# Heads attention: rotation products and two normalisations issued on GpSimd, the copy of the value rows on ScalarE

**Trace summary.** The page is one execution under the profiler, slowest core; times in us unless marked ns, Lnnn a source line. Parts: engine busy times, 40 slices in busy tenths (PEclk is TensorE's granted clock), DMA queues, the critical chain, the costliest instruction groups (busy, mean ns, idle before and its releaser), DMA issues. The chain is left out here.

```text
span 1314.9 us, 19379 instructions
## 1 busy us (share of the span) xinstructions
PE 892.0 (68%) x5056; PEld 505.6 (38%) x5057; DVE 806.4 (61%) x2194; ACT 570.8 (43%) x1029; POOL 415.2 (32%) x484
## 2 busy tenths in 40 slices
PE   2320999422557789888889878871999625659957
PEld 1220888301122233333333333230788413336634
DVE  4654555542948688889797868235555345647745
ACT  0001555620026565555555656641555213425446
POOL 3776100260312213434231303234500177411123
PEclk9999999755669898989898989775899857879979
DMA  2241322226161616262524341000322223211123
GB/s 78 70 146 34 105 86 81 73 60 109 41 107 43 105 46 111 67 105 70 95 68 81 77 63 34 13 26 28 96 82 80 81 63 86 65 49 49 40 87 114
DMA packets 116294, 95.73 MB, mean 73 GB/s; under 512 B 12720, under 2 KB 103984, under 8 KB 114144
## 3 DMA queue, kind: packets, MB, share of 16 engines
q1 hardware_dynamic: 106992, 76.32, 24.4%
q0 software_dynamic: 9232, 18.57, 5.7%
HBM read 54.47 MB, written 40.11 MB: 72 GB/s over the span
## 5 line engine op out<-in xcount | busy, mean ns | idle before, releaser
L1139 DVE TENSOR_REDUCE heads_row_max<-heads_ring_ps 128x2 f32<-128x1024 f32 x256 | 307.1, 1218 | 113.3 <-PE heads_ring_ps L951 85.7
L1075 ACT ACTIVATE heads_prob<-heads_ring_ps 128x1024 f32<-128x1024 f32 x256 | 260.8, 1024 | 227.3 <-PE heads_ring_ps L932 223.2
L951 PE MATMUL heads_ring_ps<-heads_kx,heads_qx 64*128 64x512 f32 x512 | 130.5, 511 | 75.4 <-DMA heads_qx<-heads_kx 63.4
L932 PE MATMUL heads_ring_ps<-heads_qx,heads_kx 64*128 64x512 f32 x512 | 118.7, 468 | 62.9 <-DVE heads_row_max L1139 48.6
L920 PE MATMUL heads_value_ps<-heads_prob,heads_vx 128*32 128x512 f32 x1024 | 146.5, 646 | 8.9 <-ACT heads_prob L1075 8.7
L951 PEld LDWEIGHTS heads_ring_ps<-heads_kx,heads_qx 64*128 64x128 f32 x512 | 50.8, 197 | 207.6 <-issue 157.5
L1811 POOL DMA_INDIRECT heads_result<-moe_a_sorted_y,heads_place x64 | 61.6, 962 | 130.7 <-DVE heads_place L1799 112.3
L1811 POOL DMA_INDIRECT ffn_a_result<-moe_b_sorted_y,ffn_a_place x64 | 63.0, 984 | 117.0 <-DVE ffn_a_place L1799 98.4
L932 PEld LDWEIGHTS heads_ring_ps<-heads_qx,heads_kx 64*128 64x128 f32 x512 | 50.1, 196 | 115.3 <-DVE heads_row_max L1139 80.0
L1290 POOL DMA_INDIRECT moe_b_sorted_x<-route_xn,route_at_now x64 | 66.0, 1031 | 89.8 <-DVE route_at_now L1407 60.0
L1290 POOL DMA_INDIRECT moe_a_sorted_x<-route_xn,route_at_now x64 | 66.5, 1039 | 32.8 <-issue 18.1
(11 more groups left out here) (330 smaller groups left out, 1945.7 us busy)
## 6 DMA issues: line engine op xcount, KB each, us to landing
heads_qx<-heads_spilled SPq DMA_DIRECT2D x64, 128.0 KB, 4.3
heads_kx<-heads_spilled SPq DMA_DIRECT2D x64, 128.0 KB, 6.3
heads_spilled<-heads_hi SPq DMA_DIRECT2D x24, 256.0 KB
moe_a_expert_x<-moe_a_sorted_x SPq DMA_DIRECT2D x72, 64.0 KB, 1.8
moe_a_sorted_y<-moe_a_expert_y SPq DMA_DIRECT2D x36, 128.0 KB, 1.9
moe_b_expert_x<-moe_b_sorted_x SPq DMA_DIRECT2D x72, 64.0 KB, 1.8
moe_b_sorted_y<-moe_b_expert_y SPq DMA_DIRECT2D x36, 128.0 KB, 1.9
heads_spilled<-heads_lo SPq DMA_DIRECT2D x16, 256.0 KB
```

The costliest lines, as they stand in the source:

```text
L932: last = nc.tensor.matmul(ring_ps[score_turn(at, n) % 3][:, low, :], rows(kx[at.par], head)[:, c * P:(c + 1) * P], rows(qx[at.par], head), ...
L951: last = nc.tensor.matmul(ring_ps[max_turn(at, n) % 3][:, low, :], rows(qx[at.par], head)[:, tile * P:(tile + 1) * P], rows(kx[at.par], he ...
L1075: nc.scalar.activation(prob[n % 4][:], ring_ps[score_turn(now, n) % 3][:], ACT.Exp, scale=float(DH) ** -0.5).then_inc(exp_done, 1)
L1139: nc.vector.tensor_reduce(row_max[:, half, :, slot % HALF, tile], ring_ps[max_turn(nxt, n) % 3][:], AX_X, ALU.max).then_inc(row_max_done, 1)
```

**Timings so far.**

- median of three runs: 1310.89 us
- profiled execution: 1317.06 us, span 1314.9 us
- PE (TensorE matmul) busy: 892.0 us, 68%
- DVE (VectorE) busy: 806.4 us, 61%
- ACT (ScalarE) busy: 570.8 us, 43%
- POOL (GpSimd) busy: 415.2 us, 32%
- one turn of the heads stage: 660.2 to 724.5, 64.3 us: PE 54.9, DVE 54.7, ACT 37.7, POOL 16.6 us busy

**Task.**

```python
def heads_attention(x, w_qkv, w_out, b_out):          # 16 heads of 8, x: (8, 512, 128)
    q, k, v = split_heads(x @ w_qkv)
    q, k = q * cos + rotate_half(q) * sin, k * cos + rotate_half(k) * sin
    probs = softmax(q @ k.T / sqrt(8))
    return merge_heads(probs @ v) @ w_out + b_out

x = x + 0.5 * experts(layernorm(x))                    # top 2 of 8 experts, hidden 256
x = x + heads_attention(layernorm(x), w_qkv, w_out, b_out)
x = x + 0.5 * experts(layernorm(x))
x = x + 0.5 * ffn(layernorm(x))                        # low rank, gelu
x = x + causal_attention(layernorm(x), W, b)           # one head of 128
x = x + 0.5 * ffn(layernorm(x))
```

**Patch.** The two products by cos and sin of q and of k (4 a turn, 128x512) leave VectorE: ScalarE copies each product of TensorE from PSUM to by_cos or by_sin in SBUF, and GpSimd multiplies them there in place. TensorE waits for these copies instead of for the products. The rounding copy to hi moves two steps later in ScalarE's order. The copy of the value rows into vx goes to ScalarE, and the normalisation of the next row and of the routed output to GpSimd, right behind the square roots. Left out of the diff below are the new semaphores' names, two more waits of TensorE changed from sin_done to rot_copied, and new parameters of Combined.combine, which do not change what it does.

```diff
--- before.py
+++ after.py
@@ -80,13 +80,14 @@
         nc.gpsimd.tensor_tensor(self.rstd[par][:], self.var[par][:], self.const["minus_half"][:, 0:NT],
                                 ALU.pow).then_inc(self.rstd_done, 1)
 
-    def normalise(self, dve, at):
+    def normalise(self, queue, at, unit=None):
 
         nc, u, pair, par = self.nc, at.u, at.pair, at.par
-        dve.wait_ge(self.rstd_done, u + 1)
-        dve.wait_ge(self.xt_done[par], pair)
+        unit = unit or nc.vector
+        queue.wait_ge(self.rstd_done, u + 1)
+        queue.wait_ge(self.xt_done[par], pair)
         for i in range(NT):
-            last = nc.vector.tensor_scalar(self.xn[par][:, i, :], self.x[par][:, i, :],
+            last = unit.tensor_scalar(self.xn[par][:, i, :], self.x[par][:, i, :],
                                            self.mv[par][:, i, 0:1], self.rstd[par][:, i:i + 1],
                                            ALU.subtract, ALU.mult)
         last.then_inc(self.xn_done[par], 1)
@@ -886,6 +887,11 @@
                                                 ALU.add).then_inc(res_done[at.par], 1)
                     if at := t.after(2):
                         for n in range(2):
+                            pool.wait_ge(plain_copied, at.u * 2 + n + 1)
+                            nc.gpsimd.tensor_tensor(by_cos[:], by_cos[:], w["cos"][:], ALU.mult).then_inc(cos_done, 1)
+                            pool.wait_ge(rot_copied, at.u * 2 + n + 1)
+                            nc.gpsimd.tensor_tensor(by_sin[:], by_sin[:], w["sin"][:], ALU.mult).then_inc(sin_done, 1)
+                            pool.wait_ge(cos_done, at.u * 2 + n + 1)
                             pool.wait_ge(sin_done, at.u * 2 + n + 1)
 
                             pool.wait_ge(lo_done, at.u * 2 + n)
@@ -898,8 +904,10 @@
                         router.scatter(pool, at)
                     if at := t.after(3):
                         norm.root(pool, at)
+                        norm.normalise(pool, at, nc.gpsimd)
                     if at := t.after(-1):
                         y_norm.root(pool, at)
+                        router.normalise(pool, at, nc.gpsimd)
                     if at := t.after(4):
                         norm.gather(pool, at)
 
@@ -984,7 +992,7 @@
 
                             if now:
                                 pe.wait_ge(m_negated, now.u * 2 + 2)
-                            pe.wait_ge(sin_done, (nxt.u + 1) * 2)
+                            pe.wait_ge(rot_copied, (nxt.u + 1) * 2)
                             for i in range(NT):
                                 last = nc.tensor.matmul(misc_ps[:, i * P:(i + 1) * P], xt[:, i * P:(i + 1) * P],
                                                         w["v"][:], start=True, stop=True)
@@ -997,18 +1005,18 @@
                             pe.wait_ge(xt_copied, ahead.u + 1)
                             product(ahead, w["qk"][:, 0, :], qk_done)
                         if ahead and k == QR:
-                            pe.wait_ge(cos_done, ahead.u * 2 + 1)
+                            pe.wait_ge(plain_copied, ahead.u * 2 + 1)
                             product(ahead, w["rot"][:, 0, :], qk_done)
                         if ahead and k == K:
-                            pe.wait_ge(sin_done, ahead.u * 2 + 1)
+                            pe.wait_ge(rot_copied, ahead.u * 2 + 1)
                             product(ahead, w["qk"][:, 1, :], qk_done)
                         if ahead and k == KR:
-                            pe.wait_ge(cos_done, ahead.u * 2 + 2)
+                            pe.wait_ge(plain_copied, ahead.u * 2 + 2)
                             product(ahead, w["rot"][:, 1, :], qk_done)
                         if past and k == COUNT:
 
                             if ahead:
-                                pe.wait_ge(sin_done, (ahead.u + 1) * 2)
+                                pe.wait_ge(rot_copied, (ahead.u + 1) * 2)
                             elif nxt:
                                 pe.wait_ge(v_copied, nxt.u + 1)
                             elif now:
...
@@ -1103,7 +1111,26 @@
                                     nc.scalar.copy(qx[1][row:row + 32, :, :].rearrange("p s t -> p (s t)"),
                                                    w["q_rest"][row:row + 32, :].to_broadcast([32, SLOTS * T])
                                                    ).then_inc(q_filled, 1)
-                        for n, at_step in ((0, QR + 4), (1, KR + 4)):
+                        if nxt and k == V + 1:
+                            act.wait_ge(v_done, nxt.u + 1)
+
+                            if prev:
+                                act.wait_ge(set_done[1], (prev.u + 1) * (SETS // 2))
+                            nc.scalar.copy(vx[nxt.par][:, :, :, 0:DH],
+                                           misc_ps[:].rearrange("p (i h d) -> p i h d", i=NT, h=H)
+                                           ).then_inc(v_copied, 1)
+                        for n, at_step in ((0, Q + 1), (1, K + 1)):
+                            if ahead and k == at_step:
+                                act.wait_ge(qk_done, ahead.u * 4 + 2 * n + 1)
+
+                                act.wait_ge(rope_done, ahead.u * 2 + n)
+                                nc.scalar.copy(by_cos[:], misc_ps[:]).then_inc(plain_copied, 1)
+                        for n, at_step in ((0, QR + 1), (1, KR + 1)):
+                            if ahead and k == at_step:
+                                act.wait_ge(qk_done, ahead.u * 4 + 2 * n + 2)
+                                act.wait_ge(rope_done, ahead.u * 2 + n)
+                                nc.scalar.copy(by_sin[:], misc_ps[:]).then_inc(rot_copied, 1)
+                        for n, at_step in ((0, QR + 6), (1, KR + 6)):
                             if ahead and k == at_step:
                                 act.wait_ge(rope_done, ahead.u * 2 + n + 1)
 
@@ -1140,24 +1167,6 @@
                                                     AX_X, ALU.max).then_inc(row_max_done, 1)
                         if now and k == M_B + 1:
                             negate(now, 1)
-                        if nxt and k == V + 1:
-                            dve.wait_ge(v_done, nxt.u + 1)
-
-                            if prev:
-                                dve.wait_ge(set_done[1], (prev.u + 1) * (SETS // 2))
-                            nc.vector.tensor_copy(vx[nxt.par][:, :, :, 0:DH],
-                                                  misc_ps[:].rearrange("p (i h d) -> p i h d", i=NT, h=H)
-                                                  ).then_inc(v_copied, 1)
-                        for n, at_step in ((0, Q + 1), (1, K + 1)):
-                            if ahead and k == at_step:
-                                dve.wait_ge(qk_done, ahead.u * 4 + 2 * n + 1)
-
-                                dve.wait_ge(rope_done, ahead.u * 2 + n)
-                                nc.vector.tensor_tensor(by_cos[:], misc_ps[:], w["cos"][:], ALU.mult).then_inc(cos_done, 1)
-                        for n, at_step in ((0, QR + 1), (1, KR + 1)):
-                            if ahead and k == at_step:
-                                dve.wait_ge(qk_done, ahead.u * 4 + 2 * n + 2)
-                                nc.vector.tensor_tensor(by_sin[:], misc_ps[:], w["sin"][:], ALU.mult).then_inc(sin_done, 1)
                         if prev and k - 1 in NORM:
                             i = NORM.index(k - 1)
                             dve.wait_ge(turned, prev.u * NT + i + 1)
@@ -1181,8 +1190,6 @@
                             norm.take(dve, fetched)
                         if prev and k == ROUTE_STATISTICS:
                             y_norm.statistics(dve, prev)
-                        if prev and k == ROUTE_NORMALISE:
-                            router.normalise(dve, prev)
                         if prev and k == LOGITS + 1:
                             router.choose(dve, prev)
                         if past and k == COUNT + 1:
@@ -1193,8 +1200,6 @@
                             norm.combine(dve, normed, kept, 16)
                         if normed and k == STATISTICS:
                             norm.statistics(dve, normed)
-                        if normed and k == NORMALISE:
-                            norm.normalise(dve, normed)
 
 
                         if fetched and not normed and k == TAKE + 1:
@@ -1322,10 +1327,10 @@
         self.nc.vector.tensor_copy(self.r["count"][:], self.w["base"][:]).then_inc(self.count_ready, 1)
         dve.wait_ge(self.count_ready, 1)
 
-    def normalise(self, dve, at):
-
-        dve.wait_ge(self.scattered[at.par], 16 * 2 * NT * at.pair)
-        self.norm.normalise(dve, at)
+    def normalise(self, queue, at, unit=None):
+
+        queue.wait_ge(self.scattered[at.par], 16 * 2 * NT * at.pair)
+        self.norm.normalise(queue, at, unit)
 
     def copy_xt(self, act, at):
         act.wait_ge(self.norm.xt_done[at.par], at.pair + 1)
```

(19 more changed lines are left out.)

**Forecast.** The prediction took a transfer chain behind the rotation to bound the heads stage. Six turns 8 to 10 us, two filling turns about 2 each, less 2, plus 1: about 11 us, so 1322 us, 8 in 10 between 1308 and 1333.

**Effect.** New time over old: 1.0128, so slower.

The changed kernel takes 1327.47 us (median of four runs, 1322.83 to 1330.09) against 1310.95 us before (the three runs known and one more, 1309.74 to 1313.4): a ratio of 1.0128, interval 1.0104 to 1.0152. It is about 16.5 us slower. The profiled execution after took 1329.28 us with a span of 1327.4 us.

A forecast was written before the change was run, and what follows sets the result against it.

The forecast's parts named there:

- Transfers close the turn: Heads stage, steady turn of 64.2 us: closed by the q and k spill, loads back and maxima, not by VectorE.
- the second remainder: GpSimd's last rotation operation before the spill: forecast to end near 729.8 instead of 728.4.
- VectorE's relief ends as waiting: Steady turn: time VectorE gains from normalising (2.2 us), behind the spill, comes out as a longer wait for transfers.
- The strongest rival: Spill's 22 us set by queue load, so VectorE's 2 us in six turns count: about 1299 us; faster given 0.14.
- Size of a steady turn: Heads stage: remainder 1.2 to 1.8 us later per turn, 8 to 10 us over six full turns.
- GpSimd's five operations in series: Rotation ahead of the spill: five operations of 1.28 us instead of three; second sum near 726.9 instead of 724.75.
- The filling turns: Two turns of filling, where the rotation chain stands bare: about 2 us lost in each.
- The end: Last turns without a spill return some 2 us; bare normalisation on GpSimd at the end costs about 1 us.

**Why the prediction was right.**

It said slower, 1322 us within 1308 to 1333; 1327.47 us was measured. Its mechanism held, and one of its terms was mis-sized.

- **The main cause.** Median against median, the changed kernel is 16.5 us slower (1327.47 against 1310.95 us), and about 11 of these come from one line of it: ScalarE's rounding copy to heads_hi, moved two steps later in its order, behind one more exponential. That exponential takes 1.02 us and first waits for its scores (0.7 to 2.1 us in the timelines read). Counted from the start of TensorE's last rotated product, the copy began at 7.3 us instead of 4.8 (means over six turns), and at 6.4 us where that line alone was changed in the kernel before. With that line alone changed, the kernel before took 1323.21 instead of 1311.16 us (12 us slower); with that line alone taken back, the changed kernel took 1316.43 us (11.0 us faster). Moved the other way in the kernel before, one step sooner, the copy gave 1306.57 instead of 1312.61 us.
- **Transfers close the turn.** The prediction said that a turn of the heads stage ends when the stores behind the second remainder, the loads back and the placing of the maxima have run, and not when an engine is done. (q and k are stored as two halves; the remainder of the second ends last.) That held: from the last half's first store to the placing of the next maxima it takes 32.7 to 33.9 us in all eight kernels measured, while the part ahead of the store goes from 29.8 to 33.5 us with the place of the rounding copy, and the turn with it, from 63.7 to 66.4 us. It holds less fully the other way: with the copy one step sooner the remainder ended 1.5 us sooner (5.21 instead of 6.73 us behind the start of TensorE's last rotated product), and the turn shrank by 0.7 us only, so something else is nearly as late.
- **VectorE's relief ends as waiting.** The prediction gave the 2.2 us of normalising and the 2.4 us of products a turn no worth. That held: with only the normalisations on GpSimd the kernel took 1312.29 against 1312.61 us; in the changed kernel VectorE's busy time fell by 36 us and its idle time before the row maxima rose by 57 us. The strongest rival that the prediction named, 1299 us because the later remainder would cost nothing, is ruled out by the two runs that moved only the rounding copy.
- **Size of a steady turn.** Foreseen were 1.2 to 1.8 us a turn; measured were 1.8 (66.2 against 64.4 us), 10.9 us in six turns where 8 to 10 were forecast. But the prediction laid it to GpSimd's five operations in series together with ScalarE's later copy. With the rounding copy back at its place and all five still on GpSimd the turn was 64.2 us, so the five operations by themselves cost a steady turn nothing that can be measured. In the kernel before, the second sum stood finished for 1.55 us before ScalarE rounded it (means over six turns); the five operations made the sum end 1.2 us later, inside that wait, and the remainder ended no later (6.58 against 6.73 us behind the start of the last rotated product). In the changed kernel it ended 2.55 us later, not the 1.4 us foreseen (729.8 instead of 728.4), and the turn grew by 1.8 us only, since the part behind the store took 1.0 us less. So the agreement in the size of a turn is partly luck.
- **The filling turns** are the mis-sized term. Foreseen were about 2 us each, 4 us in all; measured were 7.8. In the trace the first spill came 8.5 us later (29.7 instead of 21.2 us after row 0's x was stored), and the second filling turn returned 0.7 us. The step that was missing is GpSimd's order in the first turn: one normalisation of 3.17 us (1.26 us on VectorE) stands ahead of the gathers of the next row, and the rotation products behind them, where in the kernel before VectorE normalised and multiplied beside the gathers, which began 3.2 us sooner. Moving ScalarE's 7.23 us of fills out of the way brought about 1 us of it only, since GpSimd came free no sooner.
- **The end.** The prediction had 2 us returned in the last turns and 1 us lost at the end. From the last half's first store to the last but two of the stores of the heads stage's output it took 79.53 us before and 78.17 after, 1.4 us less; behind that these runs cannot tell.
- **The sum.** The terms of the prediction, 8 to 10, 4, less 2 and 1, add up to 11 to 13 us; "about 11" is their lower end.

What stays open: with the rounding copy back, the changed kernel is still 5 us above the kernel before (ratio 1.0045, interval 1.0028 to 1.0063). Its trace puts that in the first filling turn. But with the products back on VectorE the first spill came 5.4 us sooner (24.43 us instead of 29.85), and that kernel was no faster (1315.94 against 1316.43 us). With only the normalisations on GpSimd, and almost the same first spill (24.5 us), it was as fast as the kernel before. The last two kernels differ in nothing but the copy of the value rows, on ScalarE in the slower one: that points to this copy, but their intervals overlap and their traces put only about 1 us between them, so it is not shown. Why the part behind the store takes 1 us less in the changed kernel is not known either. Nor is it known how much of the longer turn passes through TensorE's clock: over the six turns TensorE was busy for 314.6 us at a mean granted clock of 0.87, against 308.4 us at 0.89 before (1764 and 1758 records, so a small part of the difference is records that the trace of before lacks).

**What to carry to other kernels.**

When a loop is closed by transfers, look for the last operation in front of the transfers' start and for what stands before it in its engine's program order: one exponential of 1.02 us ahead of one small copy was worth 11 to 12 us in this kernel, while the relief of the busiest elementwise engine, 104 instructions and 36 us, brought nothing. Moving work to an engine that has idle time on average also puts it behind what that engine does at that moment; read its order in the filling turns too, where nothing else hides a delay. And when a diff moves work and also changes an operation's place in an engine's order, measure each alone.

**What the runs showed of the hardware.**

Two small operations of VectorE were held while GpSimd ran a two-input operation. In the changed kernel these two, on 128x64 and 128x8 elements, grew to several times their length; groups by line, 400 to 810 (count | busy us, mean ns):

```profile
L1409 DVE COPY moe_b_tables_sent<-heads_router_spot 128x8 f32<-128x8 f32 x5 | 4.4, 884 | 0.2
...
L1404 DVE TENSOR_TENSOR heads_router_mine<-heads_router_chosen,heads_router_place 128x64 f32<-128x64 f32 x5 | 3.8, 757 | 0.0
```

The same two in the kernel before:

```profile
L1399 DVE TENSOR_TENSOR heads_router_mine<-heads_router_chosen,heads_router_place 128x64 f32<-128x64 f32 x5 | 1.1, 217 | 0.0
...
L1404 DVE COPY moe_b_tables_sent<-heads_router_spot 128x8 f32<-128x8 f32 x5 | 0.9, 171 | 0.2
```

In the changed kernel's timeline one such copy, begun at 673.31, ended at 674.37, and GpSimd's sum, begun at 673.08, at 674.35; the row maxima, which read PSUM, kept their 1.22 us. The Trainium skill, SBUF — State Buffer, Who interferes with whom, says that VectorE and GpSimd share a port pair as an exclusive lock, taken by VectorE's operations with two SBUF inputs or in a two-port mode and held for the whole instruction of whichever began first. The trace agrees for the product, which has two SBUF inputs and ended 0.07 us after GpSimd's (673.02 against 672.95); the copy has one, and whether it runs in a two-port mode no row says. Holding the copy (841 ns, mean) cost no turn time once the rounding copy was back in its place: the turn was 64.2 us, against 64.4 before.

GpSimd's normalisation of a 128x128 tile, 545 to 812 of the changed kernel:

```profile
L90 POOL TENSOR_SCALAR route_xn<-heads_y,heads_y_norm_mv,heads_y_norm_rstd 128x128 f32<-128x128 f32 x16 | 12.5, 793 | 0.7 <-issue 0.7
L90 POOL TENSOR_SCALAR heads_xn<-heads_x,heads_mv,heads_rstd 128x128 f32<-128x128 f32 x12 | 9.4, 788 | 0.3
```

On VectorE a tile took 352 to 363 ns in the kernel before, so GpSimd needs 2.2 times as long for this operation with one tile and two per-partition scalars, while GpSimd's two-input products of 128x512 took 1.28 us where VectorE's out of PSUM took 0.69 us.
